# Attention scores in three shared two-bank slots, with the two heads of a pair side by side

### What does this kernel compute?

```python
L   = einsum(q, k)   * scale
L_y = einsum(q, k_y) * scale
agg = sum(exp(clip(L_y, -15, 15)) * mask) + EPS          # first pass, over keys
w   = softplus(log(abs(L) + EPS) - log(agg + EPS)) * mask  # second pass
out = (w / (sum(w) + EPS)) @ v @ w_proj.T
```

### Which lines change?

Both passes now share one ring of slots of two PSUM banks each: two slots up to fill 20, three (banks 0 to 5) from there. A fill always holds the two heads of a pair, one in each bank, and VectorE reads both in one instruction. The first pass has three groups instead of four (tile 3; tiles 2 and 0 together; tile 1), of 1,024, 1,024 and 512 columns, and the second pass three of 1,024, 1,024 and 512 instead of four of 512 and two of 256. TensorE makes the second pass's scores with the two heads alternating. A fill waits for the reader of the fill three before it. The logarithm comes in two parts, of 1,024 and 1,536 columns, the second of them at the start of the next step, and the pieces of weighing stand between the groups. Six conversions of the projections go from ScalarE to GpSimd. The steps of batches 2 and 3 that end the attention come one step earlier, and the first part of the second routing comes behind the loop instead of in it. The fourth weights buffer, the tail's extra banks and the second bank of the weighed values are gone. The core of the diff, cut:

```diff
 SEG_MASK = (128, 0, 128)
-PIECES = {3: (0,), 4: (1,), 5: (2,), 6: (3,)}
-TAIL_PIECES = {3: (0,), 4: (1,), 5: (2, 3)}
+
+Y_TILES = (((3, 0),), ((2, 0), (0, 384)), ((1, 0),))
+Y_N = (512, 512, 256)
+Y_MASK = (0, 128, 256)
...
+SLOTS = (slice(0, 2), slice(2, 4), slice(4, 6))
+TWO_SLOTS = 7
+AV_BANK = 6
 QV_BANK = (2, 6)
 WEIGH_TILES = (0, 1, 3, 2)
-AO_K, AO_COL = 4, 256
+AO_COL = 256
 J_OFF = {0: 0, 3: 512, 1: 640, 2: 1024}
...
 def leaving(v):
 
-    e = v - 3 if v < TAIL + 3 else v - 4
-    return e if e % 2 == 0 and 0 <= e < STEPS and (e < TAIL) == (v < TAIL + 3) else None
+    return v - 3 if v % 2 == 1 and 0 <= v - 3 < STEPS else None
+
+
+def fills_before(s):
+
+    return 3 * min(s, STEPS) + 3 * max(0, min(s - LAG, STEPS))
+
+
+def a_fill(s, g):
+
+    return fills_before(s) + (2 * g + 1 if s >= LAG else g)
+
+
+def b_fill(v, g):
+
+    return fills_before(v + LAG) + (2 * g if v + LAG < STEPS else g)
+
+
+def slot(n):
+
+    return n % 2 if n < 3 * TWO_SLOTS else (3 * TWO_SLOTS + 2 - n) % 3
+
+
+def ao_fill(v):
+
+    return b_fill(v, 2) if v < STEPS else fills_before(v + LAG)
+
+
+
+HEADS_IN = {ao_fill(v): leaving(v) + 2 for v in range(STEPS + 3) if leaving(v) is not None}
 
 
...
@@ GpSimd, conversions of the projected keys and queries; the same cast for m >= 6 leaves ScalarE's after(s)
                     m = 2 * u + c
+                    if m >= 6:
+                        pool.wait_ge(s_rem, m + 1)
+                        pool.tensor_copy(SP3[u][:, 1, c * SEQ:(c + 1) * SEQ], REM[:, c, :]).then_inc(s_mid, 1)
                     pool.wait_ge(s_mid, m + 1)
...
@@ ScalarE
-            def second_pass(v):
-                act.wait_ge(s_abs, 6 * v + 6)
-                wb = weights(v)
-                for w in ([wb] if wb is not None else [head_weights(v, par) for par in range(2)]):
-                    last = act.activation(w, w, ACT.Ln, bias=1.0, scale=1.0)
-                last.then_inc(s_ln, 1)
+            def logs(v, part):
+
+                act.wait_ge(s_read, b_fill(v, (0, 2)[part]) + 1)
+                w = weights(v)[:, :, (0, SEQ)[part]:(SEQ, HEAD_W)[part]]
+                act.activation(w, w, ACT.Ln, bias=1.0, scale=1.0).then_inc(s_ln, 1)
...
             for s in range(END_STEP):
                 v = s - LAG
-                if v < TAIL + 4 and leaving(v) is not None:
+                if s > STEPS and leaving(v) is not None:
                     av_out(leaving(v))
+                if 1 <= v <= STEPS:
+                    logs(v - 1, 1)
+                if s <= STEPS and leaving(v) is not None:
+                    av_out(leaving(v))
+                if LAG <= s <= STEPS:
+                    exponentials(s - 1, 2)
+                if 0 <= v < STEPS:
+                    logs(v, 0)
                 if s < STEPS:
-                    first_pass(s, range(TB))
-                if v >= TAIL + 3 and leaving(v + 1) is not None:
-
-                    av_out(leaving(v + 1))
-                if 0 <= v < STEPS:
-                    second_pass(v)
-                if s == TURN_EARLY:
-                    copy_xnt(2, 0, 3, XNT1)
+                    exponentials(s, 0)
+                    exponentials(s, 1)
+                if s < LAG - 1:
+                    exponentials(s, 2)
                 after(s)
...
@@ VectorE
-            def clip_scores(s, i, first):
-
-                n = (i + 1) * P
-                dve.wait_ge(s_pa, 4 * s + (i + 1))
-                if not first:
-
-                    dve.wait_ge(s_e, 8 * s + (2 * i - 6))
-                bank = 2 * (i % 2)
+            def clip_scores(s, g):
+
+                n = Y_N[g]
+                dve.wait_ge(s_pa, 6 * s + 2 * (g + 1))
+                if s:
+
+                    dve.wait_ge(s_e, 8 * (s - 1) + Y_EXPS[g])
+                mask = MA[:, Y_MASK[g]:Y_MASK[g] + n].rearrange("p (o n) -> p o n", o=1)
                 dve.scalar_tensor_tensor(
-                    out=CL[i][:, :, 0:n], in0=PS[:, bank:bank + 2, 0:n], scalar=-CLIP,
-                    in1=spread(MA[:, SEQ - n:SEQ].rearrange("p (o n) -> p o n", o=1), 1, 2),
-                    op0=ALU.max, op1=ALU.min).then_inc(s_cl, 1)
-
-            def abs_scores(v, k, alone):
-
-                par, g = k % 2, k // 2
+                    out=CL[g][:, :, :], in0=PS[:, SLOTS[slot(a_fill(s, g))], 0:n], scalar=-CLIP,
+                    in1=spread(mask, 1, 2), op0=ALU.max, op1=ALU.min).then_inc(s_read, 1)
+
+            def abs_scores(v, g):
+
                 n, at = SEG_N[g], 512 * g
-                dve.wait_ge(s_pb, 6 * v + (k + 1))
-                last = v - 4 if v >= TAIL + 3 else v - 3
-                if v == 2 and k == 0:
+                dve.wait_ge(s_pb, 6 * v + 2 * (g + 1))
+                if v == 2 and g == 0:
 
                     dve.wait_ge(s_stk[2], STACK_DMAS)
                     dve.wait_ge(s_stk[5], STACK_DMAS)
-                elif v == TAIL + 3 and k == 0:
-
-                    dve.wait_ge(s_e, 2 * TB * STEPS)
-                    dve.wait_ge(s_qt, NB)
-                elif v >= 3 and v != TAIL + 3 and par == 0:
-
-                    dve.wait_ge(s_av, TB * (last // 2) + (1, 3, 4)[g])
-                bank = b_bank(k, alone)
+                elif v >= 3:
+                    dve.wait_ge(s_av, TB * ((v - 3) // 2) + (1, 3, 4)[g])
+                mask = MB[:, SEG_MASK[g]:SEG_MASK[g] + n].rearrange("p (o n) -> p o n", o=1)
                 dve.tensor_tensor(
+                    weights(v)[:, :, at:at + n].bitcast(i32),
+                    PS[:, SLOTS[slot(b_fill(v, g))], 0:n].bitcast(i32),
+                    spread(mask, 1, 2), ALU.bitwise_and).then_inc(s_read, 1)
+
+            def heads_out(v):
 
                 dve.wait_ge(s_aotp, v // 2 + 1)
                 w = 2 * (HD + 1)
+                bank = 2 * slot(ao_fill(v + 3))
                 for par in range(2):
                     at = v % HP * (HD + 1) + par * HP * (HD + 1)
                     dve.tensor_copy(
                         AO.rearrange("p i h c -> p i (h c)")[:, :, at:at + w],
+                        PS[:, bank, AO_COL:AO_COL + TB * 2 * w].rearrange("p (i r) -> p i r", i=TB)
                         [:, :, par * w:(par + 1) * w]).then_inc(s_ao, 1)
 
             def v_prefix(b):
...
                     dve.wait_ge(s_lo, 12)
-                for k in range(6):
-                    if s < STEPS and k < TB:
-                        clip_scores(s, k, s == 0)
+                for g in range(3):
                     if 0 <= v < STEPS:
-                        abs_scores(v, k, s >= STEPS)
-                    if k == AO_K and leaving(v) is not None:
-                        heads_out(leaving(v), s >= STEPS)
-                if s == TURN_EARLY + 2:
-                    route(1, 0)
+                        abs_scores(v, g)
+                    if g == 2 and leaving(v) is not None:
+                        heads_out(leaving(v))
+                    if s < STEPS:
+                        clip_scores(s, g)
                 after(s)
                 if s == LN_EARLY:
                     layer_norm(4, XN1)
+            route(1, 0)
             layer_norm(5, XN1)
...
@@ TensorE (the lines that these replace are in the listing above)
+            def slot_free(n):
+                if n == 3 * TWO_SLOTS:
+                    pe.wait_ge(s_hi, 12)
+                    pe.wait_ge(s_rem, 12)
+                elif n >= 2:
+                    pe.wait_ge(s_read, n - (1 if n < 3 * TWO_SLOTS else 2))
+                    if n - 3 in HEADS_IN:
+                        pe.wait_ge(s_ao, HEADS_IN[n - 3])
+            def scores_a(s, g):
+                b, hp, n = s // HP, s % HP, a_fill(s, g)
+                slot_free(n)
+                for i, at in Y_TILES[g]:
+                    for par in range(2):
+                        rows = slice(64 * par, 64 * par + KROWS)
+                        last = pe.matmul(PS[:, SLOTS[slot(n)], :][:, par, at:at + (i + 1) * P],
+                                         QS[rows, hp, (b * TB + i) * P:(b * TB + i + 1) * P],
+                                         YS[rows, hp, b * SEQ:b * SEQ + (i + 1) * P], start=True, stop=True)
+                        if (i, at) == Y_TILES[g][-1]:
+                            last.then_inc(s_pa, 1)
+            def scores_b(v, g):
+                b, hp, n = v // HP, v % HP, b_fill(v, g)
+                slot_free(n)
                 at = 0
                 for j in SEG_J[g]:
+                    w = SEQ - j * P
+                    for par in range(2):
+                        rows = slice(64 * par, 64 * par + KROWS)
+                        last = pe.matmul(PS[:, SLOTS[slot(n)], :][:, par, at:at + w],
+                                         KS[rows, hp, (b * TB + j) * P:(b * TB + j + 1) * P],
+                                         QPS[rows, b % 2, hp, j * P:SEQ], start=True, stop=True)
+                        if j == SEG_J[g][-1]:
+                            last.then_inc(s_pb, 1)
+                    at += w
 
             def weigh(v, piece):
 
```

(129 more changed lines are left out.)

48 lines of the change are left out of this document (13 added, 35 removed).

### Where does the old version spend its time?

How to read it: one execution, slowest core, us unless ns; L and a number is a source line. 1 busy time by engine, 2 the same in 40 slices (tenths; PEclk the granted TensorE clock), 3 DMA queues, 4 the chain that set the end, 5 groups by cost and what they waited for, 6 DMA issues and landing times.

```text
span 537.9 us, 8402 instructions
## 1 busy us (share of the span) xinstructions
PE 373.8 (69%) x2302; PEld 209.0 (39%) x2302; DVE 321.5 (60%) x789; ACT 292.9 (54%) x811; POOL 157.6 (29%) x248
## 2 busy tenths in 40 slices
PE   2605999546475458878787997887787873099990
PEld 2505999422231111223231332332332272089980
DVE  6631121176598899998979788775776357012113
ACT  2202555314599989988987777733554311045550
POOL 5474544305012240041101401014020036555441
PEclk9999999858796555768777575765877665589995
DMA  7064655209969820020000200002000024745535
GB/s 258 26 168 113 175 149 148 79 26 194 213 143 216 173 78 2 0 70 10 2 1 1 78 1 1 1 0 80 0 2 1 0 79 159 177 138 155 153 89 166
DMA packets 35332, 47.41 MB, mean 88 GB/s; under 512 B 4750, under 2 KB 21142, under 8 KB 35036
## 3 DMA queue, kind: packets, MB, share of 16 engines
q1 hardware_dynamic: 28380, 36.63, 27.0%
q0 software_dynamic: 3456, 7.12, 4.2%
q10 hardware_dynamic: 3456, 3.17, 2.4%
HBM read 22.88 MB, written 7.24 MB: 56 GB/s over the span
## 4 chain that ended last, share of the span: by engine, by line
PE 47%; DVE 23%; ACT 11%; DMA 8%; issue 7%; SPq 2%; POOL 1%; DVEq 0%; POOLq 0%
PE PS L1291 9%; PE PS L1169 9%; PE PS L1153 8%; DVE R L1007 7%; PE PS L1269 6%; ACT R L732 5%; DMA xs_d<-R 3%; DVE R L984 3%; PE PS L1319 3%; ACT CL L732 2%; DVE CL L984 2%; PE PS L1241 2%; DMA R<-R 2%; DVE R L813 2%; DVE X L931 2%
## 5 line engine op out<-in xcount | busy, mean ns | idle before, releaser
L1007 DVE TENSOR_TENSOR R<-PS,MB 128x512 int32<-128x512 int32 x183 | 104.0, 593 | 25.7 <-PE PS L1269 25.5
L741 ACT ACTIVATE R<-R 128x2560 f32<-128x2560 f32 (+1 forms) x32 | 71.6, 2236 | 26.6 <-DVE R L1007 26.5
L643 ACT ACTIVATE R<-PS,R 128x128 f32<-128x128 f32 x184 | 52.6, 368 | 56.1 <-PE PS L1153 56.1
L1269 PE MATMUL PS<-QPS,R 64*128 64x512 bf16 (+3 forms) x256 | 68.6, 379 | 19.7 <-DVE R L1007 13.6
L732 ACT ACTIVATE R<-R 128x128 f32<-128x128 f32 (+2 forms) x192 | 77.2, 407 | 9.0 <-DVE R L984 8.7
L984 DVE SCALAR_TENSOR_TENSOR R<-PS,MA 128x256 f32<-128x256 f32 (+2 forms) x96 | 64.4, 681 | 17.5 <-PE PS L1241 15.2
L1241 PE MATMUL PS<-R 64*128 64x128 bf16 (+3 forms) x256 | 52.6, 389 | 31.2 <-DVE R L984 19.5
L1291 PE MATMUL PS<-R,V 128*32 128x512 f32 (+3 forms) x488 | 68.0, 631 | 1.8 <-ACT QT L741 1.2
L513 POOL DMA_INDIRECT y_d<-R,dest x46 | 44.3, 964 | 45.7 <-DVE R L897 43.3
L897 DVE COPY R<-PS 128x128 f32 (+1 forms) x46 | 13.4, 292 | 68.2 <-PE PS L1169 68.0
L1269 PEld LDWEIGHTS PS<-QPS,R 64*128 64x128 bf16 x256 | 18.4, 101 | 90.5 <-DVE R L1007 76.4
(11 more groups left out here) (156 smaller groups left out, 490.3 us busy)
## 6 DMA issues: line engine op xcount, KB each, us to landing
R<-w SPq DMA_DIRECT2D x38, 258.0 KB, 2.7
R<-R SPq DMA_DIRECT2D x32, 256.0 KB, 7.5
R<-w SPq DMA_DIRECT2D x2, 2048.0 KB, 9.7
R<-QPS SPq DMA_DIRECT2D x16, 256.0 KB, 4.4
QPS<-R SPq DMA_DIRECT2D x32, 128.0 KB, 2.4
R<-w ACTq DMA_DIRECT2D x8, 258.0 KB, 4.1
R<-y_d SPq DMA_DIRECT2D x8, 256.0 KB, 3.7
R<-xs_d POOLq DMA_DIRECT2D x30, 64.5 KB, 2.7
```

Source lines behind the costliest of these rows:

```text
L643: last = act.activation(HT[:, k % 2, c * P:(c + 1) * P], PS[:, k % 2, c * P:(c + 1) * P], ACT.Gelu, bias=W1[:, k, F + c:F + c + 1])
L741: last = act.activation(w, w, ACT.Ln, bias=1.0, scale=1.0)
L1007: dve.tensor_tensor(head_weights(v, par)[:, at:at + n].bitcast(i32), PS[:, bank, 0:n].bitcast(i32), MB[:, SEG_MASK[g]:SEG_MASK[g] + n], AL ...
L1269: last = pe.matmul(PS[:, b_bank(k, alone), at:at + n], KS[rows, hp, (b * TB + j) * P:(b * TB + j + 1) * P], QPS[rows, b % 2, hp, j * P:SEQ ...
```

### How long did it take before?

| Item | before |
|---|---|
| median of 3 runs | 544.42 us |
| profiled execution, its own time | 539.9 us |
| profiled span | 537.9 us |
| TensorE (PE) busy | 373.8 us, 69% |
| VectorE (DVE) busy | 321.5 us, 60% |
| ScalarE (ACT) busy | 292.9 us, 54% |
| steps 0 to 11, first pass alone | 145 to 188 us of the span |
| steps 12 to 31, both passes | 188 to 348 us |
| steps 32 to 43, second pass alone | 348 to 425 us |

### Faster or slower?

Change in run time: -9.7%.

The kernel after takes 489.26 us (median of 10 runs, 486.84 to 491.32) against 543.71 us (537.44 to 654.02): a ratio of 0.903, 95% interval 0.899 to 0.907. The ratio compares runs in the fast state alone, and so leaves out the 654.02 us. The profiled execution took 488.9 us with a span of 487.2 us, 50.7 us shorter than before.

A forecast was written before the change was run, and what follows sets the result against it. Three attention stages had different limits: ScalarE first, then TensorE and VectorE stopping for each other, then TensorE. Savings of 4, 16 and 10 us against 3 us more gave 27 us off about 543: 516 us, between 500 and 534.

The forecast's parts named there:

- First stage: Attention with the first pass alone, ScalarE busy 42.8 of 43 us: six conversions leave ScalarE, about 4 us less.
- Both passes: Attention stage running both passes: step from 8.0 to 7.2 us by less score and mask work, 16 us less over 20 steps.
- Second pass alone: Last attention stage: TensorE loses about 1 us of scores per step, taken as 0.8, about 10 us less over 12 steps.
- the way to the other side: Two second-pass stages: TensorE granted 1.2 GHz, weighing stretches, steps 8.3 us, about 552 us; chance of slower 0.07.
- The routing behind the loop: First part of the routing, now behind the loop and before the last normalisation: some 3 us more.

### Why was the prediction wrong?

The forecast was 516 us, from 500 to 534. The kernel after takes 489.3 us, a ratio of 0.903 (0.899 to 0.907).

**The main cause.** VectorE hardly stands idle waiting for scores any more. In the two stages that have the second pass it idled 19.0 + 29.5 = 48.5 us before and 3.9 + 7.4 = 11.3 us after; that is 37 of the 51 us by which the span got shorter. Its waits for scores fell from 42.2 to 8.6 us. Two parts of the change are shown to carry this: the third slot, which lets TensorE make scores further ahead of VectorE, and the split of the logarithm, without which TensorE, which runs in program order, stands at the weighing with the next scores behind it. The runs took each away in turn. With two slots instead of three the kernel after took 506.6 us, 17 us more, and VectorE waited 16.1 us for second-pass scores in the stage with both passes instead of 3.9. With the logarithm in one piece it took 530.5 us, 41 us more, because TensorE stood 22.2 us for the logarithm in the stage with both passes, with the next scores behind it. The two are not a sum of parts: the split logarithm put into the kernel before took 530.2 us, 10 us off 540, and the kernel after with a whole logarithm and a later weighing took 510.3 us. The kernel before did not stop for the logarithm much (1.8 us in the last stage), because its weighing stands later. So the split did not take away a wait that was there; it lets the weighing stand early without a new one. How much belongs to the pairing of heads (six fills of a step instead of ten) was not measured by itself, and it stays a rival for part of the gain: on the chain of work that ended last, score matmuls and weighing made 41% of the stage with both passes before and 8% after, 37% and 29% of the last stage. These shares hold the work, the clock and the order together.

**First stage: six conversions off ScalarE, 4 us forecast, nothing gained.** The size was right and its place on the path was not. The six conversions had taken 3.8 us. From the first score matmul to the first of the second pass ScalarE's busy time fell from 49.8 to 45.7 us, but the stretch went from 51.1 to 50.9 us. The chain of the kernel after shows why, with start us, duration us and what ran:

```profile
145.65 2.00 PE PS L1212 x2
147.66 1.71 PE PS L1221 x4
149.36 0.58 PE PS L1255 x2
149.95 0.02 issue
149.97 1.24 DVE CL L995
```

In the first steps TensorE still makes projections (L1212, L1221) between the scores, and ScalarE waited 5.7 us for clips, four times, where it had waited 1.9 us before. In the kernel before such projections stand on the chain only once up to 157 us, and from 149.20 us on it runs through ScalarE's exponentials:

```profile
149.20 2.58 ACT R L732 x12
```

The grouping of the first pass changed in this stage too, and no run takes the two apart.

**Both passes: 0.8 us a step forecast, about 1.2 us measured.** The stage is 19.3 us shorter, and about 24 us when one step more of the second pass, which it has in the kernel after, is taken out (an estimate). The forecast expected a step of 7.2 us, with ScalarE needing nearly 7 and VectorE 6.5. It rested on 1 us less of score matmuls a step, done side by side, and on shorter VectorE work, and it named the third slot and the split logarithm without a price of their own. With every second-pass score matmul issued twice the kernel after took only 493.4 us, 4 us more, and this stage 0.8 us more; but in this stage that added only 7.7 us of busy time, where the change had saved 23.2, so part of the gain may be score work. What was gained is mostly VectorE's idle time (15.1 of 19.3 us). Its work is shorter as forecast, by 0.5 us a step against 0.6: the masks of a step went from 3.5 to 3.1 us and the clips from 3.3 to 3.1 us. A mask of 1,024 columns takes 1,210 ns where two of 512 took 681 ns each. The Trainium skill, "VectorE: DVE Perf Modes", in the section on the TRN2 errata, gives (N+151)/0.96 ns for an fp32 tensor_tensor add of N columns, measured as 691 ns at 512; at 1,024 an estimate by it is 1,224 ns. The masks here are an int32 "and" that reads PSUM, and they come within 2% of it.

**Second pass alone: 10 us forecast, 32 us measured.** This is the term that failed. The forecast was 0.8 us a step for score work of TensorE and nothing for the third slot and the split logarithm, which it named only for the stage before. It measured 2.7 us a step over 12 steps, or about 2.3 us with that one step counted here (28 us, an estimate). The runs show what was left out, in this stage of the kernel after: 48.6 us as it is, 55.1 us with two slots, 72.4 us with a whole logarithm, 61.5 us with the whole logarithm and a later weighing. The score work that was counted is the smallest of them: with every score matmul issued twice, which added 7.1 us of TensorE's busy time about as much as the change had saved (7.4), the stage took 53.9 us. In this stage the kernel before already ran the matmuls of both heads at once when it had banks for them: six matmuls of 2,048 columns in all took 0.61 us, where one of 512 columns alone took 0.38 us (start us, duration us):

```profile
387.05 0.61 PE L1269 MATMUL PS<-QPS,R 64*128 64x512 bf16 x6
```

The forecast went by TensorE's 61.7 busy of 77 us. The number to read was VectorE's 49.4 of 77 us beside a wait for scores: work and waiting took turns. About two thirds of the stage's gain (22.1 of 32.2 us) is VectorE's idle time, 4.8 us of it the wait of the normalisations that now come later. TensorE's busy time fell as well, from 65.5 to 40.9 us, and part of that is clock: eight weighing matmuls of 512 columns took 1.93 us at 1.2 GHz and 1.07 us at 2.4 GHz, with the granted clock at 0.69 of full speed before and 0.96 after.

**The clock: the way to the other side went the other way.** The forecast's danger was a clock falling to 1.2 GHz when TensorE has less to do, with a step of 8.3 us and 552 us in all. (The 552 us has the 8.3 us on the 20 steps of the first of the two stages alone; on the 12 steps of the other as well it would come to about 575 us.) TensorE's busy time fell and the clock rose, from 0.69 to 0.78 and from 0.69 to 0.96. Taking out the third slot or the split lowered it again: 0.71 and 0.88 with two slots, 0.72 and 0.76 with the whole logarithm. The Trainium skill, "TensorE: Matmul & The Clock Gate", section "A second HAM failure mode: psum-queue depth-cycling", describes a TensorE that idles briefly between groups while it cycles through banks and loses clock by it. These runs fit that but do not settle it: in the kernel before TensorE stood idle for less of the stage with both passes than after (29.1 of 154.4 us against 32.5 of 135.1) and still had the lower clock. Why the clock rose stays open. That the clock alone shortened the last stage is not shown either: when the kernel before issued that stage's scores twice, its clock there rose from 0.69 to 0.81 and the stage took 79.5 us against 80.8.

**The routing behind the loop: 3 us forecast, 1.2 us measured.** The part behind the last weighed values went from 108.2 to 109.4 us.

### What carries over to other kernels?

Where an engine that runs in order feeds another through PSUM and also has other work, subtract the fed engine's busy time from each stage: that idle time is about what deeper buffering and a better order can give back (37 of 48.5 us here), and matmul durations do not show it. Place work that waits for a third engine where its input has long been ready, and cut that input in parts if the place has to be early; test the split and the place together: the split alone gave the kernel before 10 us, while taking it out of the kernel after cost 41 us, 20 of which a later place gave back. Read a busy share of TensorE beside its clock, since the same eight matmuls were 1.93 us of busy time at half clock and 1.07 us at full clock.

### What did the runs show of the hardware?

- More TensorE instructions did not make the stages longer in proportion. Doubling 256 score matmuls added 14.8 us of TensorE's busy time to the kernel after and 4 us to its time. Doubling 96 of them in the kernel before added nothing measurable (ratio 1.002, interval 0.998 to 1.006). The granted clock went from 0.78 to 0.82 in the stage with both passes in the one, and from 0.69 to 0.81 in the last stage in the other.
- A wait of TensorE can cost twice. After 3.08 us without work the granted clock was still 1.00 from 380 to 381 us, fell to 0.72 from 381 to 382 us as the next weighing began, and stood at 0.50 until 384 us. The weighing took 1.94 us for what took 1.07 us at full clock. Such a long wait is not the only way there: a weighing of the kernel after also took 1.94 us, from 231.53 us on at 0.50, and the longest wait of TensorE in the 5 us before it was 1.17 us.
